# Three fp32r products of split weights for the first graph convolution too, with the low parts of two weight tiles made on GpSimd

### Which function is being tuned?

```python
def _rel_graph_conv(h, src, dst, etypes, norm, basis, comp, bias, loop_w, apply_relu):
    hb = jnp.einsum('nd,bdo->bno', h, basis)          # 4 bases of 512 x 512
    coef = comp[etypes]
    m = coef[:, 0, None] * hb[0][src]
    for b in range(1, basis.shape[0]):
        m = m + coef[:, b, None] * hb[b][src]
    m = m * norm[:, None]
    out = jax.ops.segment_sum(m, dst, num_segments=n) + bias + h @ loop_w
    return jax.nn.relu(out) if apply_relu else out
...
h = jnp.maximum(_layernorm(x, axis=-1), 0.0)
h = _rel_graph_conv(h, ..., basis0, comp0, bias0, loop0, True)
h = _rel_graph_conv(h, ..., basis1, comp1, bias1, loop1, False)
x = x + h
```

### What was edited?

The first convolution is written as the second is. Its h and the aggregated chunks are split into high and low parts, its five weight tiles too, and each of its 24 products of fp32 becomes three of fp32r. The low parts overwrite the fp32 weights in place. The low half of one tile in each convolution (tile 2 of the first, tile 0 of the second) is subtracted on GpSimd; the other eight tiles stay on VectorE. The weighted one-hot rows of edge chunks 8 to 15, cast by ScalarE before, are made by VectorE in one step for each part, and their ring has 6 places for 10. The adjacencies are split straight from PSUM for both convolutions. The upper four edge chunks are added up first into one bank and then into the other. The order of the products changes: two bases together, then one after the other, the loop weight first in the first convolution and last in the second. The loads of the second convolution's weights wait for places that come free later.

```diff
--- before.py
+++ after.py
...
+NORM_RING = 6
+ACT_CHUNKS = 8
+POOL_TILE = (2, 0)
+GROUPED = 12
 TILE = 8192
-PAIRS = 10 * TILE
+PAIRS = 12 * TILE
 TYPES = PAIRS + 4 * TILE
 GATE_ROWS = TYPES + NORM_RING * 2048
...
+
+        w0 = [tile(f"w0_{k}", 2 + k) for k in range(BASES + 1)]
+        w0_lo = [tile(f"w0_lo{k}", 2 + k, F32R) for k in range(BASES + 1)]
+        w0_hi = [tile(f"w0_hi{k}", 7 + k, F32R) for k in range(BASES + 1)]
+        w1 = [tile(f"w1_{k}", k) for k in range(BASES + 1)]
+        w1_lo = [tile(f"w1_lo{k}", k, F32R) for k in range(BASES + 1)]
+        w1_hi = [tile(f"w1_hi{k}", slot, F32R) for k, slot in enumerate((12, 13, 7, 8, 9))]
+        w3 = tile("w3", 5)
+        g_hl = at("g_hl", [P, 2, DC, BASES, P], F32R, PAIRS + 2 * TILE)
+        adj_hl = at("adj_hl", [P, 2, 2, BASES, P], F32R, TYPES)
+        h2_hl = at("h2_hl", [P, 2, D], F32R, TYPES + 8192)
+        h1t_hl = at("h1t_hl", [P, 2, DC, P], F32R, GATE_ROWS)
+        h2t_hl = at("h2t_hl", [P, 2, DC, P], F32R, ONES)
+        h1_hl = at("h1_hl", [P, 2, D], F32R, KEYS)
         u_w = sb("u_w", [P, DC, RANK])
         vt_w = sb("vt_w", [RANK, D])
...
             sp.dma_start(bias3[:], biases_d[3:4, :].broadcast_to([P, D])).then_inc(S["ld_bias3"], 16)
-            for b in range(BASES):
-                if b == 3:
-                    sp.wait_ge(S["kq_done"], 1)
-                sp.dma_start(base_w[1][b][:], chunks(conv_d[5 + b])).then_inc(ld_conv[5 + b], 16)
+            sp.wait_ge(S["kq_done"], 1)
+            sp.dma_start(w1[0][:], chunks(conv_d[5])).then_inc(ld_conv[5], 16)
             sp.wait_ge(S["v_done"], 1)
-            sp.dma_start(loop_w[1][:], chunks(conv_d[9])).then_inc(ld_conv[9], 16)
+            sp.dma_start(w1[1][:], chunks(conv_d[6])).then_inc(ld_conv[6], 16)
             sp.wait_ge(S["loop0_used"], 1)
+            sp.dma_start(w1[2][:], chunks(conv_d[7])).then_inc(ld_conv[7], 16)
+            sp.wait_ge(S["bases0_used"], 1)
+            for k in range(3, BASES + 1):
+                sp.dma_start(w1[k][:], chunks(conv_d[5 + k])).then_inc(ld_conv[5 + k], 16)
+            sp.wait_ge(S["bases0_used"], 2)
             sp.dma_start(w3[:], chunks(w3_d)).then_inc(ld_w3, 16)
             for i in range(2):
                 sp.wait_ge(S["x4_ready"], i + 1)
...
+
+            def low_half(w, w_hi, w_lo, highs, done, k, i):
+                c = slice(2 * i, 2 * i + 2)
+                pool.wait_ge(highs, 2 * k + i + 1)
+                pool.tensor_tensor(flat(w_lo[:, c, :]), flat(w[:, c, :]), flat(w_hi[:, c, :]).bitcast(F32), ALU.subtract).then_inc(done, 1)
+
+            for i in range(2):
+                low_half(w0[2], w0_hi[2], w0_lo[2], S["w0_hi"], S["w0_lo_p"], 2, i)
+            for i in range(2):
+                low_half(w1[0], w1_hi[0], w1_lo[0], S["w1_hi"], S["w1_lo_p"], 0, i)
...
+            def high_half(w, w_hi, landed, done, i):
+                act.wait_ge(landed, 16)
+                c = slice(2 * i, 2 * i + 2)
+                act.copy(flat(w_hi[:, c, :]), flat(w[:, c, :])).then_inc(done, 1)
+
+            def high0(k, i):
+                high_half(w0[k], w0_hi[k], ld_conv[k], S["w0_hi"], i)
+
+            def high1(k, i):
+                high_half(w1[k], w1_hi[k], ld_conv[5 + k], S["w1_hi"], i)
...
-            for c in range(3, 7):
-                weighted(c)
+            weighted(3)
+            high0(0, 0)
+            high0(0, 1)
+            weighted(4)
+            weighted(5)
+            high0(1, 0)
             act.wait_ge(S["g_done"], 1)
             act.copy(gates_sb[0:GATES * DSTM, :], ps_g[0:GATES * DSTM, :]).then_inc(S["g_taken"], 1)
+            high0(1, 1)
...
-            weighted(7)
+            weighted(6)
...
+            weighted(7)
...
-            weighted(8)
-            weighted(9)
             act.activation(table[:, 2:3], eps[:], ACT.Sqrt).then_inc(S["table_ready"], 1)
+            high0(2, 0)
+            high0(2, 1)
...
-            for c in range(10, EC):
...
+            for i in range(2):
+                h = slice(i * HALF, (i + 1) * HALF)
+                act.activation(h1_hl[:, 0, h], x1[:, h], ACT.Relu, bias=nmr[:], scale=rstd[:, 1:2]).then_inc(S["h1_hi"], 1)
...
+            high0(3, 0)
+            high0(3, 1)
+            high0(4, 0)
+            for i in range(2):
+                act.wait_ge(S["h1_turned"], i + 1)
+                act.copy(flat(h1t_hl[:, 0, 2 * i:2 * i + 2, :]), turn_banks[0][i][:, 0:HALF]).then_inc(S["h1t_hi"], 1)
+            high0(4, 1)
+            act.wait_ge(S["t_half"], 1)
+            act.copy(t_sb[:, 0, :], ps_t0[:]).then_inc(S["t0_taken"], 1)
...
+                act.copy(adj_of(norm_cols[:].rearrange("p (b n) -> p b n", b=1), k), mixed_of(k, 2 * BASES, 1)).then_inc(S["norm_cols_ready"], 1)
+            for c in range(DC):
+                act.wait_ge(S["agg0_done"], c + 1)
+                act.copy(flat(g_hl[:, 0, c, :, :]), agg_banks[c][:]).then_inc(S["g0_hi"], 1)
+            high1(0, 0)
+            high1(0, 1)
+            high1(1, 0)
+            high1(1, 1)
...
+            high1(2, 0)
...
+            def weighted_rows(c):
+                dve.wait_ge(S["t_used"], c - NORM_RING + 1)
+                for j in range(2):
+                    dve.tensor_scalar(type_n[:, c % NORM_RING, j, :], iota[:, 0:2 * P], keys[:, 2, c:c + 1], norm_hl[:, j, c:c + 1],
+                                      ALU.is_equal, ALU.mult).then_inc(S["type_n_rows_v"], 1)
...
-            for c in range(4, 9):
+            for c in range(4, ACT_CHUNKS):
                 type_rows(c)
+            low0(0, 0)
+            low0(0, 1)
+            low0(1, 0)
+            weighted_rows(8)
...
-            for c in range(10, 13):
-                type_rows(c)
+            low0(1, 1)
+            weighted_rows(9)
+            weighted_rows(10)
...
+            for c in range(11, EC):
+                weighted_rows(c)
+            for i in range(2):
+                h = slice(i * HALF, (i + 1) * HALF)
+                dve.wait_ge(S["h1_hi"], i + 1)
+                dve.tensor_tensor(h1_hl[:, 1, h], h1[:, h], h1_hl[:, 0, h].bitcast(F32), ALU.subtract).then_inc(S["h1_lo"], 1)
...
+            for i in range(2):
+                dve.wait_ge(S["h1t_hi"], i + 1)
+                dve.tensor_tensor(flat(h1t_hl[:, 1, 2 * i:2 * i + 2, :]), turn_banks[0][i][:, 0:HALF],
+                                  flat(h1t_hl[:, 0, 2 * i:2 * i + 2, :]).bitcast(F32), ALU.subtract).then_inc(S["h1t_lo"], 1)
+            dve.wait_ge(S["t_used"], EC)
+            dve.tensor_copy(t_sb[:, 1, :], ps_t1[:]).then_inc(S["t1_taken"], 1)
+            low0(3, 0)
+            for layer in range(2):
+                for k in range(3):
+                    dve.wait_ge(S["adj_hi"], 3 * layer + k + 1)
+                    dve.tensor_tensor(adj_of(adj_hl[:, layer, 1, :, :], k), mixed_of(k, BASES * layer, BASES),
+                                      adj_of(adj_hl[:, layer, 0, :, :].bitcast(F32), k), ALU.subtract).then_inc(S["adj_lo"], 1)
+            low0(3, 1)
+            for c in range(DC):
+                dve.wait_ge(S["g0_hi"], c + 1)
+                dve.tensor_tensor(flat(g_hl[:, 1, c, :, :]), agg_banks[c][:], flat(g_hl[:, 0, c, :, :]).bitcast(F32),
+                                  ALU.subtract).then_inc(S["g0_lo"], 1)
+            low0(4, 0)
+            low0(4, 1)
+            for k in range(1, 3):
+                low1(k, 0)
+                low1(k, 1)
...
+            for k in (3, 4):
+                low1(k, 0)
+                low1(k, 1)
...
-            for c in range(5, 13):
+            for c in range(5, GROUPED):
                 type_sums(c)
             turn(h1, turn_banks[0], "h1_ready", "h1_turned")
-            for c in range(13, EC):
-                type_sums(c)
-
-            pe.wait_ge(ld_conv[0], 16)
-            for c in range(DC):
-                if c == 2:
-                    pe.wait_ge(S["t_taken"], 2)
-                    pe.wait_ge(S["mix_w_ready"], 2)
-                    pe.wait_ge(S["h1_t_ready"], 2)
-                    for k, blks in enumerate(MIX_BLKS):
-                        for m, blk in enumerate(blks):
-                            mixed = pe.matmul(mix_banks[k][:, m * MIXC:(m + 1) * MIXC], t_sb[:, blk % 2, blk // 2 * P:(blk // 2 + 1) * P],
-                                              mix_w[:], start=True, stop=True)
-                        mixed.then_inc(S["mix_done"], 1)
-                pe.wait_ge(S["h1_t_ready"], c // 2 + 1)
-                last = pe.matmul(conv_acc[0][:], h1_t[:, c, :], loop_w[0][:, c, :], start=False, stop=False)
-            last.then_inc(S["loop0_used"], 1)
-            pe.wait_ge(S["adj_ready"], 3)
-            for c in range(DC):
-                pe.matmul(agg_banks[c][:], h1[:, c * P:(c + 1) * P], adj[:, 0:BASES, :].rearrange("p b n -> p (b n)"),
-                          start=True, stop=True).then_inc(S["agg_done"], 1)
-            for c in range(DC):
-                pe.wait_ge(g_ready[c], 1)
-                for b in range(BASES):
```

(180 more changed lines are left out.)

85 lines of the change are left out of this document (36 added, 49 removed).

### What does the profiler show before the change?

The page is one execution under the profiler, slowest core; times in us unless marked ns, Lnnn a source line. Parts: engine busy times, 40 slices in busy tenths (PEclk is TensorE's granted clock), DMA queues, the critical chain, the costliest instruction groups (busy, mean ns, idle before and its releaser), DMA issues.

```text
span 97.2 us, 1131 instructions
## 1 busy us (share of the span) xinstructions
PE 92.2 (95%) x384; PEld 60.3 (62%) x384; DVE 46.5 (48%) x122; ACT 45.4 (47%) x95; POOL 7.4 (8%) x24
## 2 busy tenths in 40 slices
PE   5988999999999999999999999999999999999980
PEld 4754479773548888584444444366888885757840
DVE  0999999108257110220296945935584005327031
ACT  6289253744594994221594495417280001516100
POOL 6773000000000000000000000050000000000000
DMA  1799999999999999200740000000000000000003
GB/s 19 247 336 341 407 387 388 389 388 347 266 367 388 390 384 387 111 0 7 271 161 0 0 0 0 0 0 0 0 0 0 0 0 0 7 0 0 0 0 108
DMA packets 8363, 14.81 MB, mean 152 GB/s; under 512 B 1123, under 2 KB 1379, under 8 KB 8358
## 3 DMA queue, kind: packets, MB, share of 16 engines
q1 hardware_dynamic: 8358, 14.74, 43.3%
HBM read 14.48 MB, written 0.26 MB: 152 GB/s over the span
## 4 chain that ended last, share of the span: by engine, by line
PE 87%; DVE 5%; ACT 2%; DMA 2%; issue 1%; DVEq 0%
PE ps_t L605 14%; PE ps_o L706 14%; PE ps_a L734 4%; PE ps_g L616 4%; PE ps_a L629 4%; PE ps_a L735 4%; PE ps_a L738 4%; PE ps_b L662 4%; PE ps_o L696 4%; PE ps_s L781 2%; PE ps_s L588 2%; PE ps_x L781 2%; PE ps_t L700 2%; DMA ints<-in_ints 2%; ACT L286 1%; PE ps_s L758 1%
## 5 line engine op out<-in xcount | busy, mean ns | idle before, releaser
L605 PE MATMUL ps_t<-pair_oh,type_n 128*128 128x512 f32 x64 | 16.8, 406 | 0.0
L278 ACT ACTIVATE type_n<-type_oh,norm_hl 128x256 fp32r<-128x256 f32 x32 | 13.5, 498 | 4.0 <-DVE type_oh L414 4.0
L706 PE MATMUL ps_o<-raw,r 128*128 128x512 f32 x32 | 14.2, 593 | 0.0
L605 PEld LDWEIGHTS ps_t<-pair_oh,type_n 128*128 128x128 f32 x64 | 11.7, 188 | 3.2 <-issue 0.8
L526 DVE TENSOR_TENSOR w_lo<-raw,w_hi 128x1024 fp32r<-128x1024 f32 x10 | 11.8, 1221 | 3.7 <-ACT w_hi L350 3.7
L706 PEld LDWEIGHTS ps_o<-raw,r 128*128 128x128 f32 x32 | 5.9, 191 | 7.1 <-issue 7.1
L350 ACT CAST w_hi<-raw 128x1024 fp32r<-128x1024 f32 x10 | 10.0, 1049 | 0.0
L414 DVE TENSOR_SCALAR type_oh<-iota,keys 128x256 f32<-128x256 f32 x16 | 5.4, 357 | 4.7 <-ACT type_n L278 4.7
L409 DVE TENSOR_SCALAR pair_oh<-iota,keys 128x512 fp32r<-128x512 f32 x16 | 6.7, 481 | 0.0
L734 PE MATMUL ps_a<-w_hi,g_hl 128*128 128x512 f32 x16 | 6.4, 403 | 0.0
L735 PE MATMUL ps_a<-w_lo,g_hl 128*128 128x512 f32 x16 | 6.3, 391 | 0.0
(11 more groups left out here) (249 smaller groups left out, 136.7 us busy)
## 6 DMA issues: line engine op xcount, KB each, us to landing
raw<-in_conv SPq DMA_DIRECT2D x10, 1024.0 KB, 13.9
raw<-in_wkq SPq DMA_DIRECT2D x2, 512.0 KB, 4.8
raw<-in_wv SPq DMA_DIRECT2D x1, 1024.0 KB, 8.0
raw<-in_w SPq DMA_DIRECT2D x1, 1024.0 KB, 5.1
r<-in_x SPq DMA_DIRECT2D x1, 256.0 KB, 2.7
bias<-in_biases SPq DMA_DIRECT2D x1, 256.0 KB, 9.4
out<-h SPq DMA_DIRECT2D x2, 128.0 KB, 1.7
u_w<-in_u SPq DMA_DIRECT2D x1, 128.0 KB, 13.6
```

What stands on the lines that cost most here:

```text
L278: act.activation(type_n[:, c % NORM_RING, j, :], type_oh[:, c % ONES_RING, :], ACT.Copy, scale=norm_hl[:, j, c:c + 1]).then_inc(S["type_n_ ...
L605: last = pe.matmul(ps_t[i][:], type_n[:, c % NORM_RING, j, i * P:(i + 1) * P], pair_oh[:, c, :], start=(c == 0 and j == 0), stop=(c == EC ...
L706: last = pe.matmul(conv_acc[0][:], g_sb[:, c, b, :], base_w[0][b][:, c, :], start=False, stop=(c == DC - 1 and b == BASES - 1))
```

### What were the times without the change?

| | |
|---|---|
| time, median of 3 runs | 99.3 us (99.02 to 99.46) |
| the profiled execution: time, span | 98.97 us, 97.2 us |
| TensorE matmul busy | 92.2 us, 95% of the span |
| VectorE busy | 46.5 us, 48% |
| ScalarE busy | 45.4 us, 47% |
| GpSimd busy | 7.4 us, 8% |
| granted TensorE clock | 1.0 |
| DMA | 14.81 MB |

### What happened to the run time?

The kernel now needs 4.2% less time.

The kernel now takes 94.91 us (94.83 to 95.20, 4 runs), against 99.16 us (98.94 to 99.46, 4 runs) for the kernel before: a ratio of 0.9575, with a 95% interval of 0.9542 to 0.9607. The profiled execution took 94.83 us, with a span of 93.0 us.

The account below looks back on a forecast made before the run. TensorE's matmuls were taken to bound the kernel through both convolutions. From 99.3 us, 24 x 0.17 = 4.1 us came off for the first convolution's products and 0.1 was added for small waits: 95.3 us, range 94.6 to 96.9.

Parts of the forecast that it names:

- What bounds the kernel: From before the first convolution to the end of the second, TensorE's matmuls form the chain of waits without a gap.
- The sum: Whole kernel: 99.3 us, less 4.1 for 24 products of the first convolution, plus 0.1, gives 95.3 us.
- small waits: An allowance of 0.1 us added to the forecast time.
- The gaps for the new work: First casts fit ScalarE's 1.89 us wait for rows; VectorE's three subtractions and rows, about 4.4 us, nearly fit its 4.15.
- the late weight loads: Weight loads that come late were said to have several microseconds too.
- The estimate of 2.9 us for a half: GpSimd's subtraction of 1024 columns, from 735 ns for 256; first convolution's two start near 29 us, wanted near 47.
- VectorE's subtractions at 1.22 us throughout: VectorE subtracts eight more halves, less two of the second convolution, at 1.22 us each.
- its way to end slower: Attention's sums, softmax, first normalization delayed, or GpSimd and VectorE slowing each other: TensorE idles about 5 us, about 100.2; slower 0.04.
- each low part would be ready in time: By the order of the streams, each low part is ready before TensorE wants it.

### Why was the prediction right?

**What bounds the kernel.** The prediction said that TensorE's products set the time through both convolutions, without a gap. Three runs show it. The first convolution went from 22.89 to 18.72 us, 4.17 of the 4.25 us by which the time fell (99.16 to 94.91 us). With all the new work on the other engines kept and only the 24 products of the first convolution made fp32 again, the kernel took 99.04 us, against 99.24 for the kernel before. With a fourth fp32r product in each of the 24 it took 100.31 us, 5.4 above the kernel after, where 24 x 0.2275 gives 5.5. So the cause of the gain is that three fp32r products (3 x 0.228 = 0.68 us) replace one fp32 product of 0.86 us, 24 times.

**The sum.** It put 4.1 us on the products and allowed 0.1 us for small waits: 95.3 us. Measured were 94.91. The first convolution gave 4.17 with its small waits in it: by unrounded prices the products are worth 24 x (0.86 - 0.6825) = 4.26, so the small waits were about the 0.1 us allowed. The kernel before measured 99.16 beside the new one, for the 99.3 that the sum began with.

**The gaps for the new work.** The prediction put ScalarE's casts into 1.89 us of waiting and VectorE's three subtractions with a chunk of rows, 4.4 us, near the 4.15 us ahead of the sums. They took 3.49 and 0.72 us, VectorE had 0.64 us left over and began on the sums at 21.63 us, for 21.62 before. The prediction also gave the late weight loads several microseconds. The last two were issued at 52.8 and 53.2 us and landed within 8.0 us, and ScalarE came to cast them at 64.03 us without having waited for them.

**GpSimd.** The estimate of 2.9 us for a half met the mean, 2922 ns, by luck: none of the four took it. The first two, at 28.9 to 33.8 us, took 2.4 each and were wanted near 47; the other two took 3.4 each, as they waited their turn with VectorE.

**What the prediction left out of its reckoning.** It priced VectorE's subtractions at 1.22 us throughout and kept the quarrel between GpSimd and VectorE for its way to end slower. It happened, and it took the form of turns. At 49 to 60 us VectorE had six subtractions in its queue and GpSimd two. VectorE's first took 1.22 us, its second and third 3.43 us each, as each was held until GpSimd's was done, and the three behind GpSimd's end 1.21 us again: 11.32 us in all. Without GpSimd beside them eight took 9.16 us, 1.145 each. At that pace the 4.5 us behind GpSimd's end held 3.9 of the six, so that 2.1 were done in the 6.8 us in which GpSimd did 2, where VectorE alone does 5.9. It lost 3.8 halves for the 2 that it was spared. The Trainium skill says of this, on its page "SBUF — State Buffer", in the section "Who interferes with whom", that a VectorE instruction with two inputs in SBUF contends with a GpSimd instruction that reads SBUF, since its second input comes through the read interface that they share, and that this is an exclusive lock. The trace agrees: with the waits taken off, GpSimd's two halves are 2.27 us each and VectorE's 1.2 or less, and they stand one behind the other.

**Why that did not cost time.** The late work ended just ahead of need: the first half of the low part of h2, the input of the second convolution, was ready at 60.70 us, and the product that reads it began at 60.85 us. The prediction said that each low part would be ready in time but had reckoned none of these delays, so that it held at this point was in part luck. With all ten tiles on VectorE the time was 94.83 us, the same. The share on GpSimd, one half of what the change is named for, is therefore no part of the gain.

**How thin the slack is.** With one of the three products left out of the first convolution, 5.5 us less work for TensorE, the kernel took 96.85 us in its one execution, 1.9 more than the kernel after. TensorE reached the low part of h2 3.7 us ahead of VectorE, and was granted only 1.2 of its 2.4 GHz for 6.3 us behind the wait. With the wait filled by matmuls of zeros it took 93.94 us, so 2.9 us of that execution were the clock. With two of VectorE's subtractions moved behind h2's low part, and no filler, it took 91.98 and 92.53 us where the clock stayed full (93.18 and 93.46 where it did not), and the wait fell from 3.7 to 1.5 us, so it was VectorE's queue. The gain of the measured change was all there because with three products TensorE came to h2's low part as late as VectorE did; there VectorE had no pause left in the kernel after, and one of 1.16 us in the one with everything on VectorE.

### What carries over to other kernels?

Where TensorE has no gap, price a change of number format by product (here 3 x 0.228 against 0.86 us) and then check each engine that feeds it, at the point where its result is wanted, with the price that its instructions have beside their neighbours. Elementwise work moved from VectorE to GpSimd can cost VectorE more than it saves while both read SBUF: look at VectorE's single instructions in the stretch where GpSimd is busy, as a mean spreads one that was held (2.16 us for 0.40) over all the others. A cut in TensorE's work that opens a wait of some microseconds can cost more than it gains, as the clock can fall with the wait: 5.5 us less work ended 1.9 us later here.

### What did the runs show of the hardware that I had not expected?

- Beside GpSimd's subtractions VectorE did 2.1 subtractions in 6.8 us for the 5.9 it does alone, one of VectorE's and one of GpSimd's by turns; a whole run with four more of them on VectorE had next to no more VectorE time in them (23.3 for 23.1 us).
- A small instruction can be caught too: one step of 128 x 128 on VectorE (L565) took 1136 ns beside GpSimd, for 0.24 us in the kernel before, and one of 128 x 256 with a single tensor as its input (L463) 2158 ns, for some 400. Each ended about 0.15 us after the GpSimd subtraction that it ran beside.
- It works the other way as well: GpSimd's two sums for h2 took 2.41 us with VectorE's subtractions beside them, for 1.42.
- In a wait of 3.7 us without matmuls TensorE's granted clock fell to half, and it stayed there for about 6.3 us though TensorE was busy again. That cost 2.9 us in the one execution that was taken; 30 small matmuls of zeros in the wait kept the full clock in all four executions. With a wait of 1.5 us the mean granted clock was 1.0 in two executions of four and 0.981 in the other two, of which no trace was kept.
